# The low halves of the intermediate move from VectorE to GpSimd in the opening tile of a macaron block

**Trace summary.** One profiled execution on the slowest core, in us unless ns is written; L12 is line 12 of the kernel. 1 busy time (PEld: TensorE's weight loads), 2 busy tenths in 40 slices (PEclk: granted clock), 3 DMA queues, 4 the chain that ended last, 5 costly groups with the idle time before them and its releaser, 6 DMA issues.

```text
span 719.7 us, 13049 instructions
## 1 busy us (share of the span) xinstructions
PE 698.2 (97%) x5036; PEld 601.7 (84%) x5036; DVE 470.0 (65%) x977; ACT 420.1 (58%) x634; POOL 195.2 (27%) x170
## 2 busy tenths in 40 slices
PE   7879999999999999999999999999999999999997
PEld 4767888988888888888888888888888988888886
DVE  7898844478676787767877667877575643343333
ACT  3444433334877877877876877777877843233322
POOL 6464200110424424324333333432424210000000
PEclk9999999999999999999999999999999999999999
DMA  3742001413303303205104015025000000000000
GB/s 112 232 128 76 9 1 25 52 14 44 47 1 46 45 1 60 33 1 74 17 10 76 7 23 67 3 37 83 2 2 3 1 31 1 1 0 30 1 1 29
DMA packets 24910, 25.65 MB, mean 36 GB/s; under 512 B 2578, under 2 KB 23058, under 8 KB 24850
## 3 DMA queue, kind: packets, MB, share of 16 engines
q1 hardware_dynamic: 24850, 24.83, 18.2%
HBM read 9.80 MB, written 2.10 MB: 17 GB/s over the span
## 4 chain that ended last, share of the span: by engine, by line
PE 71%; DVE 12%; ACT 8%; issue 5%; POOL 1%; DMA 1%; SPq 0%; DVEq 0%; ACTq 0%
PE ps L813 39%; PE ps L864 7%; PE ps L866 6%; PE ps L867 6%; ACT Pf L476 2%; DVE T L628 2%; DVE dT L610 2%; PE ps L985 2%; ACT L433 2%; PE ps L962 2%; PE ps L1008 2%; PE ps L926 2%; PE ps L967 1%; PE ps L907 1%; DVE wf L620 1%
## 5 line engine op out<-in xcount | busy, mean ns | idle before, releaser
L813 PE MATMUL ps<-yT,WU 128*128 128x512 f32 x768 | 201.6, 398 | 4.8 <-POOL WU L361 4.8
L813 PE MATMUL ps<-yT,WG 128*128 128x512 f32 x762 | 201.8, 400 | 0.1
L813 PEld LDWEIGHTS ps<-yT,WU 128*128 128x128 f32 x768 | 142.1, 189 | 34.7 <-POOL WU L361 5.9
L383 POOL TENSOR_TENSOR Pl<-Pf,Ph 128x768 f16<-128x768 f32 x64 | 105.9, 1658 | 191.5 <-ACT Ph L483 191.4
L813 PEld LDWEIGHTS ps<-yT,WG 128*128 128x128 f32 x762 | 134.2, 188 | 23.5 <-issue 0.2
L628 DVE TENSOR_TENSOR T<-ps,T 128x512 f32<-128x512 f32 x120 | 82.6, 688 | 107.1 <-PE ps L813 89.5
L437 ACT ACTIVATE ih<-T 128x512 fp32r<-128x512 f32 x120 | 75.8, 632 | 119.8 <-DVE T L628 119.5
L864 PE MATMUL ps<-WD,ih 128*128 128x256 f32 x480 | 139.9, 291 | 3.1 <-POOL WD L361 2.1
L867 PE MATMUL ps<-WD,il 128*128 128x256 f32 x480 | 135.0, 281 | 0.0
L866 PE MATMUL ps<-WD,ih 128*128 128x256 f32 x480 | 134.7, 281 | 0.0
L433 ACT ACTIVATE T<-ps 128x512 f32<-128x512 f32 x120 | 71.7, 598 | 100.8 <-PE ps L813 100.3
(11 more groups left out here) (115 smaller groups left out, 888.4 us busy)
## 6 DMA issues: line engine op xcount, KB each, us to landing
QS<-HL SPq DMA_DIRECT2D x48, 128.0 KB, 4.5
KS<-HL SPq DMA_DIRECT2D x48, 128.0 KB, 4.4
out<-X SPq DMA_DIRECT2D x8, 256.0 KB, 2.4
X<-in_x SPq DMA_DIRECT2D x1, 1536.0 KB, 7.1
wqs<-in_wqkv SPq DMA_DIRECT2D x1, 768.0 KB, 4.9
X<-in_x SPq DMA_DIRECT2D x2, 256.0 KB, 3.0
pk<-in_gate_pk SPq DMA_DIRECT2D x4, 128.0 KB, 2.8
sc<-in_gate_sc SPq DMA_DIRECT2D x4, 128.0 KB, 2.4
```

The lines of the kernel that those rows point to most:

```text
L383: pool.tensor_tensor(Pl[:, p % 2], Pf[:, p % 2], Ph[:, p % 2], ALU.subtract).then_inc(pl_done, 1)
L813: mm = pe.matmul(out, w[:, a, kt, col], b(kt), start=(kt == 0 and j == 0), stop=(kt == KT - 1 and j == 2))
```

**Old kernel.**

| | before |
|---|---|
| median of three runs | 720.8 us |
| profiled execution, its own time | 721.77 us |
| its span on the core | 719.7 us |
| opening tile, 11 to 93 us: PE busy | 73.31 us of 82 |
| opening tile: VectorE busy | 72.29 us |
| opening tile: ScalarE busy | 36.65 us |
| opening tile: GpSimd busy | 37.62 us |
| opening tile: granted TensorE clock, 1 is full | 0.96 |
| next tile, 93 to 165 us: PE busy | 72.00 us of 72 |

**Task.**

```python
def ffn(x):                      # x: 2048 tokens x 256; gate, up: 2048 x 256, down: 256 x 2048
    Wg, Wu, Wd = dequant(gate), dequant(up), dequant(down)   # 4-bit codes times a scale per 32
    return (gelu(x @ Wg.T) * (x @ Wu.T)) @ Wd.T
x = x + 0.5 * ffn(layernorm(x))
x = x + attention(layernorm(x))  # 8 batches x 256 positions, 16 heads of 16, causal, linear bias
x = x + 0.5 * ffn(layernorm(x))
```

**Modification.** Four things change. The low halves of the intermediate are made by GpSimd in the opening tile, each ahead of the low halves of the weights of that step, and counted by a semaphore of their own; the down product waits for that one there. VectorE adds epsilon to the variance for the first normalisation, and GpSimd only takes the power. The first gate product waits for each part of its operands just before it needs it, and takes the low halves of the weights in a loop behind the high ones. Three dummy matmuls (`WARM // 4`) follow the first transposes.

```diff
@@ GpSimd
             def inv_std(k):
-                pool.wait_ge(bn2, SUB * (k + 1))
-                pool.tensor_tensor(ve[:, :], mv[:, :, 1], epst[:, :], ALU.add).then_inc(ve_done, 1)
+                if k > 0:
+                    pool.wait_ge(bn2, SUB * (k + 1))
+                    pool.tensor_tensor(ve[:, :], mv[:, :, 1], epst[:, :], ALU.add).then_inc(ve_done, 1)
                 pool.wait_ge(ve_done, k + 1)
                 pool.tensor_tensor(rstd[:, :], ve[:, :], mhalf[:, :], ALU.pow).then_inc(rstd_done, 1)
...
+            def inter_low(N):
+                pool.wait_ge(hi_done, N + 1)
+                pool.tensor_tensor(ring((il, ilx), N), ring((T, Tx), N), ring((ih, ihx), N).bitcast(F32),
+                                   ALU.subtract).then_inc(lo_pool, 1)
...
                     for n in (n0, n0 + 1):
+                        if f == 0:
+                            inter_low(n)
                         for r in rounds_at(f, n):
                             w_low(r)
@@ VectorE
                     dve.bn_aggr(mv[:, s, :], st6[:, s, :]).then_inc(bn2, 1)
+                if k == 0:
+                    dve.wait_ge(bn2, SUB)
+                    dve.tensor_scalar(ve[:, :], mv[:, :, 1], EPS, None, ALU.add).then_inc(ve_done, 1)
...
-                    inter_low(N)
+                    if f > 0:
+                        inter_low(N)
...
-                    inter_low(N + 1)
+                    if f > 0:
+                        inter_low(N + 1)
@@ TensorE
             def gate(f, n):
                 N = NT * f + n
-                if f == 0 and filled(GATES, n):
+                if N > 0 and f == 0 and filled(GATES, n):
                     pe.wait_ge(w_lo, filled(GATES, n))
...
                 for kt in range(KT):
+                    pe.wait_ge(w_hi, kt + 1)
                     pe.wait_ge(yh_done, kt + 1)
-                    for a in range(2):
-                        pe.matmul(ps[:, GATE, :], WG[:, a, kt, col], yT[:, 0, kt, :], start=(kt == 0 and a == 0), stop=False)
+                    pe.matmul(ps[:, GATE, :], WG[:, 0, kt, col], yT[:, 0, kt, :], start=(kt == 0), stop=False)
+                for kt in range(KT):
+                    pe.wait_ge(w_lo, kt + 1)
+                    pe.matmul(ps[:, GATE, :], WG[:, 1, kt, col], yT[:, 0, kt, :], start=False, stop=False)
...
                 pe.wait_ge(hi_done, N + 1)
-                pe.wait_ge(lo_done, N + 1)
+                if f == 0:
+                    pe.wait_ge(lo_pool, N + 1)
+                else:
+                    pe.wait_ge(lo_done, N + 1 - NT)
...
             transpose_y(0, 1, SCORE + 1)
+            for _ in range(WARM // 4):
+                pe.matmul(ps[:, ACC, :], identb[:, :], mask[:].unsqueeze(1).to_broadcast([P, SUB, P]), start=True, stop=True)
```

More of the change, by code:

```diff
@@ L167, in macaron_kernel @@
         lo_done = sem("lo_done")
+        lo_pool = sem("lo_pool")
         d_done = sem("d_done")
```

**Effect.** The edit cost 1.2% of the run time.

The changed kernel takes 730.77 us (median of 4 runs, 730.21 to 732.06) against 720.8 us (median of 4 runs, 720.62 to 722.71): the ratio is put at 1.0123, with a 95% interval of 1.0097 to 1.0149, a little below the quotient of the two medians, 1.0138. The change makes the kernel about 10 us slower. The profiled execution has a span of 730.2 us, 10.5 us more than before.

A forecast was written before the change was run, and what follows sets the result against it. Opening tile bound by TensorE waiting for low halves of weights, which VectorE and GpSimd make in turn. Sum: 4.8 - 0.6 = 4.2 us, minus about 0.7 for slack, 3.5 us slower: 724.3 us, range 716.5 to 729.0.

The forecast's parts named there:

- the mechanism that was put first: Opening tile: GpSimd's new subtraction and VectorE hinder each other in SBUF, delaying weights TensorE awaits; chance of slower 0.60.
- six steps of the opening tile: Tiles 5 to 10 of the intermediate, up to the awaited up weights: 0.8 us more each, 4.8 us in all.
- Behind them TensorE has work enough: After the six bound steps of the opening tile: TensorE has enough work and bounds later tiles, so no loss counted.
- The hold: Opening-tile step: GpSimd's subtraction holds VectorE for its 1.4 us, 0.6 us saved there; 6.15 us in place of 5.35.
- slack in steps with lighter rounds: Opening-tile steps with lighter rounds of weights: slack takes about 0.7 us off the predicted loss.
- The start: First normalisation: VectorE's epsilon saves at most the 0.6 us waited for rstd.
- The parted gate wait and the three dummy matmuls: At the start: they fill time in which TensorE waited anyway; counted as nothing.
- The strongest way to the other side: Opening tile: GpSimd's subtraction falls into VectorE's gaps, gaining six times 0.6 us plus 0.6 us: 716.6 us; chance of faster 0.25.

**Why the prediction was right in its direction and wrong in its size.**

The prediction was 724.3 us with a range up to 729.0 us; measured were 730.77 us against 720.8 us. The direction was right, and so was the mechanism that was put first. Two steps of the prediction failed: it confined the loss to six steps of the opening tile, with "Behind them TensorE has work enough" for the rest, and it had no term for TensorE's clock. The main cause is the low half of the intermediate on GpSimd: with it put back on VectorE, and the rest of the change kept, the kernel took 721.85 us beside 722.84 us for the kernel before on that chip (ratio 0.9995, 0.9978 to 1.0012). GpSimd's subtraction of two SBUF tiles holds up VectorE's dequantization in SBUF, the weights come late, and TensorE waits for them.

The starts (us) of T, VectorE's product of the gate and the up result, in the opening tile show where the time went; a step is the time from one product to the next. The last two columns are the changed kernel with 47 dummy matmuls in five of TensorE's six longest waits, and the changed kernel whose GpSimd subtraction is cut to 16 of 512 columns.

| product | before | after | after, waits filled | after, 16 columns |
|---|---|---|---|---|
| 0 | 16.57 | 16.15 | 15.98 | 16.05 |
| 4 | 30.60 | 31.99 | 31.65 | 29.18 |
| 5 | 36.17 | 39.75 | 37.95 | 35.33 |
| 8 | 54.74 | 59.26 | 57.42 | 52.32 |
| 9 | 59.70 | 66.99 | 63.83 | 60.24 |
| 10 | 64.94 | 72.71 | 69.55 | 64.87 |
| 11 | 70.29 | 78.83 | 75.68 | 69.92 |
| 12 | 74.80 | 84.55 | 80.15 | 74.44 |

1. **The hold, right.** The prediction said that a GpSimd subtraction of 1.4 us would hold VectorE for its length, and that a step would grow from 5.35 to 6.15 us. Measured were 6.12 us. That the two agree so closely is in part luck: the dU pair grew by 1.09 us (0.75 to 1.84 us) and not by 1.4 us, and the dT pair ahead of it by 0.27 us (2.36 to 2.63 us), which the prediction did not have. With the subtraction cut to 16 of 512 columns the same step took 5.05 us; the 1.07 us between are the 1.06 us by which GpSimd's operation was shorter. The Trainium skill, "SBUF — State Buffer", section "Who interferes with whom", says that GpSimd shares its ports with the second port pair of VectorE under an exclusive lock, and that whoever issues first has it for the whole instruction. It adds that an operation of VectorE with at most one SBUF input, outside its two-port modes, does not take part. The trace agrees: the dU pair grew from 0.75 to 1.84 us, and the product from PSUM stayed at 0.68 us.
2. **Which steps pay, wrong.** The prediction counted six steps, from product 5 to product 11, at 0.8 us each, 4.8 us, took 0.7 us off for slack in steps with lighter rounds (a round is a batch of weights of 256 or 512 columns made between two products), and put everything outside them at nothing. The six steps did grow by 4.96 us together, but this is luck: only two of them grew by 0.8 us (0.76 us from 6 to 7, 0.77 us from 10 to 11), one got 0.15 us shorter (7 to 8), and one grew by 2.77 us (8 to 9). Outside the six the time grew by 1.81 us from product 0 to 4, where the rounds have 256 columns, by 2.19 us from 4 to 5, by 1.21 us from 11 to 12, and by 0.7 us behind that. So the prediction was short by these, and TensorE did not have work enough behind the six: up product 12 waited 3.45 us for its weights. Slack worked the other way too. In the steps from 4 to 5, 8 to 9 and 11 to 12 the next product depends on weights for which TensorE waits. The 0.6 us taken off VectorE had stood behind the making of those weights, and in the first two of these steps VectorE waited for TensorE afterwards in any case (1.03 and 1.13 us before). So the saving bought nothing there, and the hold of the weights counted in full: 6.17 us in three steps, with the low clock in it.
3. **The clock, missed.** The prediction had no term for the granted clock. It was 0.91 in 11 to 103 us against 0.96 before, and down to its lower level of 1.2 GHz (0.50 in 60 to 63 us) behind waits of 1.77 and 1.74 us. With five of the six longest waits filled by dummy matmuls the three steps above took 6.30, 6.41 and 4.47 us in place of 7.76, 7.73 and 5.72 us, together 4.03 us less. With 8 more dummy matmuls in the sixth, ahead of the first down product, the whole kernel took 727.82 us, beside 731.66 us for the changed kernel on the same chip. Where the clock falls differs between executions: in a second profile of the unedited changed kernel the step from 4 to 5 took 6.19 us and not 7.76 us. The Trainium skill, "TensorE: Matmul & The Clock Gate", section "What's actually happening", has a clock gate that passes half of the pulses when TensorE has been idle; the six matmuls of up product 12 agree, 2.93 us behind the long wait and 1.66 us with the wait filled.
4. **The start, right and without weight.** At most 0.6 us were forecast for VectorE's epsilon, and all 0.6 us stood in the sum; the first product came 0.42 us earlier. With the low halves back on VectorE and the start kept as changed, no gain in time is clear of the noise. The parted gate wait and the three dummy matmuls were counted as nothing: the granted clock in 12 to 15 us rose from 0.58 to 1.00, and the first product stood behind VectorE's own dequantization and was not bound by TensorE.

The account up to product 12 is -0.42 (start) + 1.81 (product 0 to 4) + 2.19 (4 to 5) + 0.94 (5 to 8) + 2.77 (8 to 9) + 1.25 (9 to 11) + 1.21 (11 to 12) = 9.75 us; another 0.7 us come up to the last product and stay, which makes the 10.5 us between the spans. On one chip the loss is 8.92 us by the medians. Of these 3.84 us go away when the waits are filled with dummy matmuls (4.4 and 2.5 us by the spans of two pairs of profiled executions), and 5.08 us stay with the granted clock at 1.00. The change added less than 3.84 us to the cost of the low clock: the kernel before has a fall of its own, its up product 8 taking 2.80 us where 1.66 us were measured at the full clock. The 5.08 us are the hold and the waits that follow from it; this is by elimination, as the loss went away whole with the subtraction back on VectorE, and with it cut to 16 columns.

The strongest way to the other side, that GpSimd's subtraction falls into gaps of VectorE, is refuted: it met a dU or dT pair in each of the 12 steps that make weights. Issued behind the low halves of the weights, it met that of the next step in its place, and the kernel took 729.52 us.

**What to carry to other kernels.**

Before an SBUF operation moves from VectorE to GpSimd, ask what VectorE has to do in SBUF meanwhile: if it is busy there, it saves its own time (here 0.6 us) but is held while GpSimd's operation runs (here 1.46 us, of which 1.09 us came on top of the dU pair). Count the saving only in steps where the engine that is relieved sets the pace, and the new cost in every step where the chain to the bottleneck passes through it. A longer wait of TensorE costs more than itself when the granted clock falls in it; the stretches with a low granted clock say where, and a few dummy matmuls there measure how much.

**What was not expected of the hardware.**

- The low clock lasted longer behind two waits of 1.77 and 1.74 us, with one product between them, than behind one longer wait. In the changed kernel the granted clock was 0.60, 0.50 and 0.77 in the three stretches from 57 to 66 us. In the kernel before, the six matmuls of up product 8 ran at the lower level behind a wait of 2.91 us, and within 0.6 us of the start of the next product its matmuls were back at 0.28 us each:

```profile
51.90 2.80 PE L813 MATMUL ps<-yT,WU 128*128 128x512 f32 x6 [2.91 <-POOL WU L361]
```

- The length of a wait alone did not tell whether the clock would fall. In one profile of the changed kernel the first down product waited 2.13 us and the gate product behind it ran at full pace; in a second profile of the same kernel it waited 2.09 us and that gate product took 2.75 us. The two gate products:

```profile
23.20 1.54 PE L827 MATMUL ps<-yT,WG 128*128 128x512 f32 x6
```

```profile
23.48 2.75 PE L827 MATMUL ps<-yT,WG 128*128 128x512 f32 x6
```

- With GpSimd's subtraction cut to 16 columns, one of 128x16 took 0.40 us at 67.78 us, while VectorE ended its dT pair, and 0.22 us at 85.99 us, while VectorE stood idle. Even so small an operation is stretched beside VectorE.
- In the same kernel the step from product 8 to 9 took 60.24 - 52.32 = 7.92 us against 4.96 us before. TensorE had waited 2.31 and 1.05 us just ahead of it and at its start, and its clock fell as in the changed kernel. These are the stretch and, in TensorE's timeline, the gate product of that kernel:

```profile
54.00:57.00 3.00, 3.00 (x14) 2.81 (x14) 1.79 (x4) 0.00 (x0) 0.00 (x0) 0.50 0.35 114
```

```profile
56.06 2.75 PE L827 MATMUL ps<-yT,WG 128*128 128x512 f32 x6
```

The gate products of the kernel before in 56 to 86 us took 1.55 us each. The clock thus took back part of what less work on both engines had gained, and that kernel ended only 0.34% below the kernel before.
